# Query and key rows copied by DMA in place of selection products, numerators turned by a float32 product, and a shorter list of expert blocks

## What was changed

The changed kernel does four things at once.

- The `select` products and their copies are gone. SyncE stores the three parts of queries and keys to DRAM (each part as often as it is needed) at steps 7 and 8 of a sequence, and loads them back into the 48-row layout at steps 9 and 10 for the next sequence. All three attentions get this.
- The four transposes per unit become four ordinary float32 products with the identity.
- A mixture routes parts of 8, 8 and 16 tiles; experts have a fixed region in DRAM, the parts before the last only run full blocks, and the whole has 32K+E-1 blocks for E experts with K chosen (71, 107 and 71) in place of 32K+3E (88, 132 and 88). The DRAM addresses of a block's rows now come from a register. The answers are gathered in four lots, the last of 4 tiles.
- The clearing of the DRAM buffers for the mixtures moves from the start of the program to the quantized layer, and covers 454 blocks in place of 132.

```diff
-        self.select = self.sb("select", [P, 2, PARTS, GROUPS, P], BF16)
+        self.operand_rows = nc.dram_tensor("operand_rows", [2, D, len(Q_PARTS), SEQ], BF16).ap()
...
-Q_PARTS, K_PARTS = (0, 0, 1, 1, 0, 2), (0, 1, 0, 1, 2, 0)
+Q_PARTS, K_PARTS = (0, 0, 0, 1, 1, 2), (0, 1, 2, 0, 1, 0)
+RUNS = (((0, 3, 0, True), (3, 2, 1, True), (5, 1, 2, True)), ((0, 3, 0, False), (3, 2, 0, False), (5, 1, 0, False)))
...
-    RAW_AT, SPLIT_AT, SELECT_AT, PREPARE_AT = 1, 3, 7, 9
-    SELECTS = 2 * GROUPS // 2
+    RAW_AT, SPLIT_AT, ROWS_AT, LOAD_AT, PREPARE_AT = 1, 3, 7, 9, 9
...
             for e in range(2):
                 for kt in range(QT):
-                    ins = pe.transpose(self.b_tr[u % 2][:, (e * QT + kt) * P:(e * QT + kt + 1) * P],
-                                       self.p[:, u % P_RING, e, self.pad + kt * P:self.pad + (kt + 1) * P],
-                                       m.ident[:, :])
+                    ins = pe.matmul(self.b_tr[u % 2][:, (e * QT + kt) * P:(e * QT + kt + 1) * P],
+                                    self.p[:, u % P_RING, e, self.pad + kt * P:self.pad + (kt + 1) * P],
+                                    m.ident[:, :], start=True, stop=True)
             ins.then_inc(self.t_full, 1)
...
-        def select(b, bank, n):
-
-            which, first = divmod(2 * n, GROUPS)
-            to = bank()
-            if n == 0:
-                pe.wait_ge(self.qk_split, b + 1)
-            for g in range(2):
-                for part in range(PARTS):
-                    ins = pe.matmul(to[:, g * SEQ:(g + 1) * SEQ], m.select[:, which, part, first + g, :],
-                                    self.parts[part][:, which * SEQ:(which + 1) * SEQ],
-                                    start=(part == 0), stop=(part == PARTS - 1))
-            ins.then_inc(self.proj_full, 1)
-
...
-            pe.wait_ge(self.proj_free, self.taken(b, self.proj_steps))
+            for loaded in self.rows_loaded:
+                pe.wait_ge(loaded, 2 * 16 * (b + 1))
...
+    def store_rows(self, sp, b, which, first):
+
+        sp.wait_ge(self.qk_split, b + 1)
+        sp.sem_inc(self.sync_fence, 1)
+        if not first:
+
+            for loaded in self.rows_loaded:
+                sp.wait_ge(loaded, 2 * 16 * b)
+                sp.sem_inc(self.sync_fence, 1)
+        for row, count, part, same in RUNS[which]:
+            frm = self.parts[:, part:part + (1 if same else count), which, :]
+            sp.dma_start(self.m.operand_rows[which, :, row:row + count, :],
+                         frm.broadcast_to([P, count, SEQ]) if same else frm).then_inc(self.rows_stored[which], 16)
+
+    def load_rows(self, sp, b, j, half, scored):
+
+        for which in range(2):
+            sp.wait_ge(self.rows_stored[which], 16 * len(RUNS[which]) * (b + 1))
+            sp.sem_inc(self.sync_fence, 1)
+        if scored is not None:
+            sp.wait_ge(self.sc_full, scored)
+            sp.sem_inc(self.sync_fence, 1)
+        for which in range(2):
+            frm = self.m.operand_rows[which, :, :, :].rearrange("(g s d) n k -> s (d n) g k", s=2, d=HD)[half]
+            sp.dma_start(self.qk[HALF * half:HALF * half + DEPTH, which, j, :, :], frm).then_inc(self.rows_loaded[half], 16)
+
+    def sync(self, sp, each_unit=None):
+
+
+        def one(b, j, first, last):
+            for step in range(UNITS):
+                if each_unit is not None:
+                    each_unit(b, step, last)
+                if last:
+                    continue
+                for n in range(2):
+                    if step == self.ROWS_AT + n:
+                        self.store_rows(sp, b + 1, n, False)
+                    if step == self.LOAD_AT + n:
+                        self.load_rows(sp, b + 1, 1 - j, n, None if first else UNITS * b)
+
+        for n in range(2):
+            self.store_rows(sp, 0, n, True)
+        for n in range(2):
+            self.load_rows(sp, 0, 0, n, None)
+        self.sequences(sp, one)
...
-        def take_selected(b, j, bank, n):
-            which, first = divmod(2 * n, GROUPS)
-            act.activation(self.qk[:, which, j, first:first + 2, :].rearrange("p g n -> p (g n)"), bank()[:, :],
-                           ACT.Copy).then_inc(self.proj_free, 1)
...
-SPANS = (8, 16, 8)
+SPANS = (8, 8, 16)
 FIRST_TILE = [sum(SPANS[:h]) for h in range(len(SPANS))]
 WIDEST = max(SPANS)
-PADS = 8
+REGION = TOKENS // P
+REGION_LOG2 = 5
+GATHERED = (16, 24, 28, 32)
 W_RING, XB_RING, Y_RING, G_RING = 8, 8, 4, 8
 AHEAD = 3
-
-
-def blocks_of(experts, top):
-
-    return [tiles * top + experts for tiles in SPANS]
+GATHER_LAG, GATHER_PACE = 4, 0.6
+
+
+def full_blocks(tiles, experts, top):
+
+    return tiles * top - (experts - 1)
+
+
+def begun_blocks(tiles, experts, top):
+
+    return tiles * top + experts - 1
+
+
+def parts_of(experts, top):
+
+    ends = [full_blocks(FIRST_TILE[h] + SPANS[h], experts, top) for h in range(len(SPANS) - 1)]
+    ends.append(begun_blocks(TILES, experts, top))
+    return [end - start for start, end in zip([0] + ends, ends)]
+
+
+def used_blocks(experts, top):
+
+    return REGION * experts + parts_of(experts, top)[-1]
...
+                both[n] = sp.value_load(both_i[b:b + 1, h:h + 1], min_val=0, max_val=E * used - 1)
+                ex = both[n] // used
                 sp.dma_start(wring[:, slot, :], package[ds(ex, 1)].rearrange("e p c -> (e p) c")).then_inc(w_full[slot], 16)
+
+            both = {}
+
+            def rows_at(buffer, n):
+                at = both[n] % used
+                return by_block(buffer)[ds(at, 1)].rearrange("n p d -> (n p) d")
 
             def load_rows(n):
                 if n >= XB_RING:
                     sp.wait_ge(turned, n - XB_RING + 1)
-                sp.dma_start(xb[:, n % XB_RING, :], xd[n * P:(n + 1) * P, :]).then_inc(xb_full[n % XB_RING], 16)
+                sp.dma_start(xb[:, n % XB_RING, :], rows_at(xd, n)).then_inc(xb_full[n % XB_RING], 16)
 
             def store_rows(n):
                 sp.wait_ge(y_ready, n + 1)
-                sp.dma_start(yd[n * P:(n + 1) * P, :], y[:, n % Y_RING, :]).then_inc(y_stored[n % Y_RING], 16)
+                sp.dma_start(rows_at(yd, n), y[:, n % Y_RING, :]).then_inc(y_stored[n % Y_RING], 16)
 
...
-            sp.dma_start(select_words, arrays["select"]).then_inc(loaded["a0"], 16)
             for stage in WEIGHTS:
                 if stage not in LATE:
                     load(sp, stage)
+
+        def clear_dispatch(sp):
             sp.wait_ge(zeros_set, 1)
             for part in dispatch_parts:
                 sp.dma_start(part, areas["arena2"][:, 0:part.shape[1]]).then_inc(zeros_stored, 16)
...
-                h = part_of(n)
-                if h and n >= first_block[h] + 6 and answers[done][0] < h:
+                while done < len(answers) and combined_at[done] <= n:
```

More of the change, by code:

```diff
@@ L257, in __init__ @@
         self.fv = m.carve(QT * D)
-        self.parts = [half(2 * SEQ) for _ in range(PARTS)]
+        self.parts = half(PARTS * 2 * SEQ).rearrange("p (n w k) -> p n w k", n=PARTS, w=2)
         self.left_over = m.carve(2 * SEQ)
@@ L280, in __init__ @@
         self.qk_split, self.v_split = sem("qk_split"), sem("v_split")
+        self.sync_fence = sem("sync_fence")
+        self.rows_stored = [sem(f"rows_stored{w}") for w in range(2)]
+        self.rows_loaded = [sem(f"rows_loaded{s}") for s in range(2)]
         self.fence, self.pool_fence = sem("fence"), sem("pool_fence")
@@ L356, in wait_qk @@
                 pool.wait_ge(self.proj_free, self.taken(b, self.v_taken - 1))
+                if not first:
+                    for stored in self.rows_stored:
+                        pool.wait_ge(stored, 16 * len(RUNS[0]) * b)
             def wait_v():
@@ L365, in splits @@
             v = [self.v[:, j, :, :, n, 0:HD].rearrange("p k h d -> p (k h) d") for n in range(PARTS)]
-            qk = split(b, self.parts, self.f, self.left_over, self.qk_chain, self.qk_split)
+            parts = [self.parts[:, n, :, :].rearrange("p w k -> p (w k)") for n in range(PARTS)]
+            qk = split(b, parts, self.f, self.left_over, self.qk_chain, self.qk_split)
             v = split(b, v, by_head(self.fv), by_head(self.left_over_v), self.v_chain, self.v_split)
@@ L701, in _ @@
             A.gpsimd(pool, each_unit=negate_top)
+        @block.sync
+        def _(sp):
+            A.sync(sp)
         @block.tensor
@@ L1089, in store, with each_unit @@
                     .then_inc(p_stored[u % P_RING], 16)
[L1091 to L1097, removed]
+            def each_unit(b, u, last):
+                store(b, u)
+                if u == 5:
+                    band(b, 1)
+                if u == PAIRS + 5 and not last:
+                    band(b + 1, 0)
             band(0, 0)
-            A.sequences(sp, one)
+            A.sync(sp, each_unit)
             for s in range(P_RING):
@@ L1365, in layer0_mlp, with _ @@
     with nc.Block() as block:
+        @block.sync
+        def _(sp):
+            beside(sp)
```

(101 more changed lines are left out.)

100 lines of the change are left out of this document (53 added, 47 removed).

## The computation

```python
# one of the three attentions (layer 3), heads of 8 features
q, k, v = proj(Wq, bq), proj(Wk, bk), proj(Wv, bv)          # (B, 16, 256, 8)
attn1 = jnp.einsum('bhqd,bhkd->bhqk', q, k)
attn2 = jnp.einsum('bhqd,qkd->bhqk', q, rk2)
attn = jax.nn.softmax((attn1 + attn2) / scale, axis=-1)
...
# one of the three mixtures (layer 2), 12 experts, 3 per token
topw, sel = jax.lax.top_k(x @ Wg, 3)
h = gelu(einsum('bsd,edh->ebsh', x, Wup) + bup)
y = einsum('ebsh,ehd->ebsd', h, Wdown) + bdown
out = einsum('bse,ebsd->bsd', cw, y)
```

## Where the time went without the edit

| what | before |
|---|---|
| time, median of three | 3771.53 us |
| profiled execution, its span | 3765.45 us, 3763.7 us |
| TensorE busy over the span | 2870.1 us (76%) |
| VectorE, ScalarE, GpSimd busy | 2418.0, 2045.7, 1098.7 us |
| selection products (L464), busy | 378.5 us in 2304 |
| transposes of numerators (L417), busy | 668.5 us in 3072 |
| copies of the selected rows (L526), busy | 224.6 us in 384, 585 ns each |
| attention of layer 0, 540 to 600 us: TensorE, VectorE, ScalarE busy, clock | 52.31, 48.92, 41.32 us, 0.73 |
| attention of layer 2, 1860 to 1920 us: the same | 53.87, 49.42, 52.11 us, 0.78 |
| attention of layer 3, 2940 to 3000 us: the same | 53.01, 46.83, 47.40 us, 0.72 |
| mixture of layer 2, 2280 to 2340 us: the same | 54.28, 16.87, 28.86 us, 1.00 |

### One profiled run, no edit

The page is one execution under the profiler, slowest core; times in us unless marked ns, Lnnn a source line. Parts: engine busy times, 40 slices in busy tenths (PEclk is TensorE's granted clock), DMA queues, the critical chain, the costliest instruction groups (busy, mean ns, idle before and its releaser), DMA issues. The chain is left out here.

```text
span 3763.7 us, 77407 instructions
## 1 busy us (share of the span) xinstructions
PE 2870.1 (76%) x20969; PEld 2101.9 (56%) x20969; DVE 2418.0 (64%) x8183; ACT 2045.7 (54%) x4794; POOL 1098.7 (29%) x1397
## 2 busy tenths in 40 slices
PE   5888888554757658888897588829788888887784
PEld 3555555332446536666665478725555555566684
DVE  5888888846364448888878522243588788788422
ACT  4666666402411148888886244413688787753121
POOL 2222222002044321111110550341544454510614
PEclk8667767555869958778775699969687777768897
DMA  6000000000037500000000487716333333354564
GB/s 247 1 0 0 0 0 0 1 0 1 0 98 201 163 27 2 1 1 0 0 1 1 147 227 200 212 35 281 94 88 89 95 89 90 94 102 87 172 181 130
DMA packets 368862, 297.01 MB, mean 79 GB/s; under 512 B 163046, under 2 KB 314956, under 8 KB 367588
## 3 DMA queue, kind: packets, MB, share of 16 engines
q1 hardware_dynamic: 354276, 264.85, 24.6%
q0 software_dynamic: 14336, 29.39, 2.6%
HBM read 168.55 MB, written 125.57 MB: 78 GB/s over the span
## 5 line engine op out<-in xcount | busy, mean ns | idle before, releaser
L509 ACT ACTIVATE scratch<-scratch 128x256 f32<-128x256 f32 x1536 | 696.0, 502 | 346.3 <-POOL scratch L698 165.0
L417 PE MATMUL bank<-ident,scratch 128*128 128x128 f32 x3072 | 668.5, 356 | 99.1 <-DVE scratch L582 78.8
L417 PEld LDWEIGHTS bank<-ident,scratch 128*128 128x128 f32 x3072 | 431.9, 177 | 336.3 <-issue 195.4
L582 DVE SCALAR_TENSOR_TENSOR scratch<-bank,scratch 128x512 f16<-128x512 f32 x768 | 524.4, 683 | 58.2 <-ACT scratch L517 36.1
L406 PE MATMUL bank<-keep 48*128 48x256 bf16 x1536 | 370.7, 332 | 24.0 <-DVE scratch L1175 10.7
L464 PE MATMUL bank<-scratch,select 128*128 128x256 bf16 x2304 | 378.5, 311 | 7.1 <-POOL scratch L349 7.1
L436 PEld LDWEIGHTS bank<-scratch 128*128 128x128 f16 x6144 | 297.7, 105 | 116.7 <-DVE scratch L588 77.7
L436 PE MATMUL bank<-scratch 128*128 128x27 bf16 (+1 forms) x6144 | 290.8, 180 | 67.3 <-DVE scratch L588 64.1
L2011 POOL DMA_INDIRECT scratch<-answers,scratch x224 | 212.1, 947 | 419.1 <-DMA answers<-scratch 257.0
L1806 PE MATMUL bank<-scratch,arena 128*128 128x128 f32 x2464 | 333.6, 279 | 0.0
L517 ACT ACTIVATE scratch<-bank 128x512 f16<-128x512 f32 x512 | 300.7, 587 | 58.5 <-PE bank L417 57.2
(11 more groups left out here) (249 smaller groups left out, 4714.3 us busy)
## 6 DMA issues: line engine op xcount, KB each, us to landing
arena<-in_experts SPq DMA_DIRECT2D x176, 256.0 KB
numerators<-scratch SPq DMA_DIRECT2D x256, 168.0 KB
arena<-in_experts SPq DMA_DIRECT2D x132, 322.0 KB
relative_keys<-scratch SPq DMA_DIRECT2D x32, 832.0 KB, 3.5
scratch<-dispatched SPq DMA_DIRECT2D x308, 64.0 KB
answers<-scratch SPq DMA_DIRECT2D x308, 64.0 KB
arena<-relative_keys SPq DMA_DIRECT2D x128, 144.0 KB
scratch<-numerators SPq DMA_DIRECT2D x32, 312.0 KB, 3.6
```

The source lines that it names most:

```text
L417: ins = pe.transpose(self.b_tr[u % 2][:, (e * QT + kt) * P:(e * QT + kt + 1) * P], self.p[:, u % P_RING, e, self.pad + kt * P:self.pad + ( ...
L509: ins = act.activation(self.p[:, u % P_RING, e, self.numbers], self.s[:, u % S_RING, e, :], ACT.Exp, bias=self.ext[:, u % S_RING, e:e + 1] ...
L582: dve.scalar_tensor_tensor(self.pT[:, slot, 1, :], self.b_tr[u % 2][:, :], NUMERATOR_SCALE, self.pT[:, slot, 0, :], ALU.mult, ALU.subtract ...
```

## Measured

Change in run time: -4.5%.

The changed kernel takes 3604.18 us (median of four runs, 3592.26 to 3612.74) against 3770.36 us before. The ratio is 0.955, with a 95% interval from 0.951 to 0.9589. The profiled execution has a span of 3597.2 us against 3763.7 us, so 166.5 us less.

The account below looks back on a forecast made before the run. With selection gone and full clock held, VectorE was taken as the attentions' next limit after TensorE. 3771 less 230 us for the attentions and 100 us for the mixtures gave 3440 us, between 3290 and 3620 us.

Parts of the forecast that it names:

- The mixtures, forecast at 100 us: Mixtures: 249 blocks in place of 308 and a shorter last gather, less some losses, were counted as 100 us saved.
- The 59 blocks saved: Block loops of the mixtures: at about 2.0 to 2.3 us a block, 59 fewer blocks were worth 130 us.
- The smaller last gather: End of each mixture: a shorter last gather was to add some gain, with no size given.
- Smaller first parts and the register work of SyncE: Mixtures: first parts waiting for scatters and more SyncE register work per block stood against the gain, without a separate figure.
- The attentions, forecast at 230 us: Three attentions: 4.8 us less for each of 48 sequences, so 230 us less.
- the full clock would hold: Attentions: with selection gone, float32 products would keep TensorE at full clock, with 1.7 us of its work per unit.
- a sequence would then take 37 to 38 us: Attentions: VectorE as next limit, about 34.5 us busy per sequence, with imperfect packing from unit to unit.
- The price of the product: Turning of numerators: four float32 products take 0.90 us at full clock, about 0.25 us per unit over transposes there.
- the starting value: Attentions of the kernel before: a sequence was taken to last 42 us.
- The floor: Attentions: 37 to 38 us per sequence at full clock, estimated from VectorE being 49 of 60 us busy.
- The reason given for the clock: TensorE in the attentions: transposes seem not to hold the full clock, while ordinary products do; no size given.
- The strongest way to be slower: Attentions: float32 products at clock 0.50 take about 1.8 us per unit, giving about 3870 us; chance of slower 0.08.

## Review

### Why the prediction was right about the range and wrong about its parts

The time was forecast at 3440 us within 3290 to 3620, and came at 3604.18, near the edge: 167 us less where 330 were forecast. The direction was right. The main cause of the measured gain is the shorter work of the mixtures: with the changed mixtures and the moved clearing alone, the attentions left as they were, the kernel took 3612.24 us against 3763.87, so 152 of the 166 us. That the total stayed in the range owes something to luck: the mixtures brought 52 us more than forecast, which made up for a quarter of what the attentions fell short.

**The mixtures, forecast at 100 us, brought 152.** The 59 blocks saved were priced at 130 us, and the three block loops became 127 us shorter; that term was right. The smaller last gather was put at "some"; the ends of the three mixtures became 44 us shorter. Smaller first parts and the register work of SyncE were counted as a loss of 30 us or more. A block did take longer, 2.32, 2.48 and 2.37 us for 2.27, 2.44 and 2.31 in the three mixtures, but that is only some 12 us over all blocks.

**The attentions, forecast at 230 us, brought 21** in the profiled executions (1967.6 for 1988.5 us). Of these some 10 us are lost again ahead of layer 3, where the first copied rows come late. By the times of the mixtures alone and of the whole change 8 us are left (3612.24 and 3604.18), and the intervals of the two ratios (0.955 to 0.9618, and 0.951 to 0.9589) overlap. Two steps of the prediction failed here: that the full clock would hold, and that a sequence would then take 37 to 38 us. The price of the product and the starting value were off as well.

**The full clock did not hold.** It was taken from stretches of the kernel before in which selection products ran at full clock. In the changed kernel the clock was 0.87, 0.85 and 0.77 in the three attentions. In a stretch of layer 0 at full clock VectorE is nearly full (1.86 of 2.00 us) and TensorE is busy 1.39 of 2.00. Then the clock falls: four products take 2.08 us instead of 1.13, TensorE is busy 2.00 of 2.00, and a unit takes 2.75 us instead of 2.1. Between 400 and 480 us the clock fell three times, each time after windows in which TensorE had been busy 1.24 to 1.40 of 2.00 us; but the like from 468 to 474 us (1.40, 1.39 and 1.24) brought no fall, so when it falls isn't settled.

**The product costs more than was priced.** It was put at 0.90 us for four at full clock, so 0.25 us over the transposes' 0.66. But 0.90 is a step of the chain that ended last, and 0.66 a length in a timeline. The timeline of the kernel before has 1.06 us for the same eight records in the last mixture:

```profile
3597.42 1.06 PE L1806 MATMUL bank<-scratch,arena 128*128 128x128 f32 x8
```

In the attentions of the changed kernel it was 1.13 us. So the product costs 0.40 to 0.47 us more than the transposes at full clock, and is not cheaper than transposes at half clock (1.05 us). In all, it was busy 1073.3 us for the 668.5 of the transposes, more than the 378.5 us of selection removed.

The runs show what that costs. With the rows still copied but the transposes put back, the kernel took 3553.22 us, 51 us less (44 us by the ratios), though the clock stood at 0.52 to 0.57 in the attentions. At half clock the transposes need 1.09 us and a unit of layer 0 2.11 us, so TensorE still fits under VectorE. 38 of the 51 us come in layer 3, where the changed kernel's clock is lowest. A copy of the rows is thus worth 59 us with transposes (3612.24 to 3553.22), and 4 us with products (3608.48 to 3604.18), which is within the noise. The product gives back what the copy won.

**The floor was set too low, and this is the largest part of the miss.** The forecast was 37 to 38 us per sequence at full clock. With two useless products added to each unit the clock was 0.99, 0.95 and 0.91 and the attentions took 592.5, 638.0 and 666.0 us, that is 37.0, 39.9 and 41.6 us for each of 16 sequences. The estimate from VectorE's busy share holds for layer 0 (535.9 of 592.5 us busy) and is 2 to 4 us short for the others, where VectorE is busy only 537.4 of 638.0 and 551.5 of 666.0 us; what paces them was not followed up. The starting value of 42 us per sequence was high too: by the first and last weighing it was 41.4. So of the 209 us that were missing, 28 were never there (48 sequences at 42 us are 2016 us, not 1988.5), 71 lie between the change and nearly full clock (1967.6 and 1896.5 us), and 110 below what nearly full clock gave. Even that brings 92 us over the kernel before, not 230.

**The reason given for the clock was wrong.** The prediction said that transposes don't seem to hold the clock and ordinary products do. Two useless transposes per unit, added to the changed kernel, raised it from 0.87, 0.85 and 0.77 to 1.00, 0.95 and 0.93, as much as two useless bfloat16 products did (0.99, 0.95, 0.91). And with transposes plus four useless products, about the same TensorE time as the change's products at full clock, the clock was 0.93, 0.85 and 0.79. In these runs more TensorE work per unit raised the clock, of either kind. The Trainium skill ("TensorE: Matmul & The Clock Gate", Part 4: PE-mode transpose) says that a transpose does not count as busy in the same way for the full clock; these runs do not agree, and the measurement decides.

**The strongest way to be slower**, float32 products at half clock throughout, did not occur: the products raised the clock, from 0.57, 0.54 and 0.52 with transposes to 0.87, 0.85 and 0.77. But in the part of the time that they did spend at half clock they cost even more than was said there, 2.08 us for four and not 1.8.

What stays open: at about the same clock, 0.91 to 1.00, the two useless transposes give 3530.22 us ahead of the turned numerators and 3578.76 us ahead of the scores. So the 78 us that useless work ahead of the turning wins are not from the clock alone.

### What to carry to other kernels

Before paying for a higher clock, look at which engine paces the stretch. In layer 0 VectorE set 2.1 us per unit, and transposes fitted under it at half clock; the more expensive product fitted only at full clock, and the clock did not stay there. A step that only fits at full clock has to be costed at both levels, with the share of time that it will spend at each. Compare durations only within one kind of view: a step of a chain and a length in a timeline are not the same measure. And in a change of several parts, cost each part alone: the list of blocks cut by a fifth carried the gain, and behind it was hidden that the product gave back what the copied rows had won.

### What the runs showed of the hardware

- Less clock and more speed: the kernel at a clock of 0.52 to 0.57 in the attentions (3553.22 us) beat the one at 0.77 to 0.87 (3604.18 us).
- Work added, time won: two useless products per unit, 768 units, took the changed kernel from 3604.18 to 3525.86 us (0.955 to 0.9363 of the kernel before).
- Transposes and ordinary products raised the clock alike: two of either per unit took it from 0.87, 0.85 and 0.77 to 1.00, 0.95 and 0.93, or to 0.99, 0.95 and 0.91.
- Four float32 products of 128x128 took 1.13 us at full and 2.08 us at half clock, with eight weight loads; four transposes took 0.66 and 1.05 to 1.11 us with four.
- Storing zeros beside the quantized layer (454 blocks of 128 rows of 128 float32 values in two buffers, so 59.5 MB) ran at 425 GB/s from 720 to 780 us and at 430 GB/s from 760 to 840 us. The stretch around it, from the last weighing of layer 0 to the first block of layer 1, took 407.9 us for 399.4 before.
